# Two layers of attention and feed-forward on one core: residual bias, net inputs, and five other steps and transfers at other places of the plan

### What is the reference?

```
x = layernorm(x + attn0(x))        # 4 x 2048 tokens, width 256, 16 heads, random-feature attention
x = layernorm(x + ffn0(x))         # inputs and weights rounded to FP4 in blocks of 16; silu(gate) * up, down
x = layernorm(x + attn1(x))        # low-rank keys and values, rotation by the head's index, softmax
x = layernorm(x + moe(x))          # 8 experts, 2 per token, capacity 160, in 2 groups of 4096 tokens

attn0:  q, k, v = x @ W + b
        phi(z) = (exp(z @ orf.T / d_k**.25 - |z|**2 / (2 * sqrt(d_k))) + 1e-6) / sqrt(64)
        num = phi(q) @ (phi(k).T @ v);  den = phi(q) @ sum(phi(k));  out = num / den @ Wo.T + bo
```

### What was edited?

It moves steps in the plan; no instruction is added or taken away.

- For the last four chunks `res` goes from behind the second `pq` to behind the fourth, and the stream of the net's inputs gets empty entries, so that `qx`, `xa` and `xb` come later.
- `prep_order` puts two of the four `pv` behind the q half and two behind the k half.
- In phase 2a a background step follows two of three maxima, no longer one of two.
- The loads of experts 0, 1 and 2 go from the start of group 15 to its steps 8, 24 and 40; expert 3 and the gathers from step 52 to step 56.
- `fetch(13, 3)` goes from step 62 to step 57 of group 12.
- Of the first five `ys` of the last group, two go behind the second half's statistics and normalisation in the plan.

```diff
+WEIGHTS = {8: 0, 24: 1, 40: 2}
 def queries_order(b, chunks, stats):
-        yield [("pq", C, 0, 1), ("res", C)]
+        yield [("pq", C, 0, 1)] + ([("res", C)] if b < 3 else [])
         yield [("pq", C, 1, 0)]
         yield [("num", C, 0)]
-        yield [("pq", C, 1, 1)]
+        yield [("pq", C, 1, 1)] + ([("res", C)] if b == 3 else [])
 def inputs_order(G):
-    for step in (("qx", G), ("xa", G), ("xb", G, 0), ("xb", G, 1), ("xb", G, 2), ("xb", G, 3)):
-        yield [step]
+    yield from [[]] * 4
+    yield [("qx", G)]
+    yield [("xa", G)]
+    yield []
+    yield [("xb", G, 0), ("xb", G, 1)]
+    yield [("xb", G, 2)]
+    yield [("xb", G, 3)]
+    yield []
 def prep_order(b):
-        for w in "qk":
+        for i, w in enumerate("qk"):
             for ht in range(2):
                 yield [("pp", b, c, w, ht)]
             yield [("ps", b, c, w)]
-        for j in range(4):
-            yield [("pv", b, c, j)]
+            for j in range(2):
+                yield [("pv", b, c, 2 * i + j)]
 def final_order(g):
         yield [("gp", g, 0), ("gp", g, 1), ("yp", g, 0), ("yn", g, 0)]
-        yield [("ys", g, 0), ("yp", g, 1), ("yn", g, 1), ("ys", g, 1)]
+        yield [("ys", g, 0, 0, 3), ("yp", g, 1), ("yn", g, 1), ("ys", g, 0, 3, 5), ("ys", g, 1)]
 def make_plan():
-        if made % 2 == 0 and made > EARLY + 2 and ("mx", 0, 0) not in plan:
+        if made % 3 and made > EARLY + 2 and ("mx", 0, 0) not in plan:
             background()
...
-            if n == 15:
-                plan += [("we", e) for e in range(3)]
-        if n + 1 < 16 and st % 16 == FETCH:
+        if n == 15 and st in WEIGHTS:
+            plan.append(("we", WEIGHTS[st]))
+
+        if n + 1 < 16 and st % 16 == (9 if (n, st // 16) == (12, 3) else FETCH):
...
-        if step == 64 * 15 + 52:
+        if step == 64 * 15 + 56:
             plan.extend([("we", 3)] + [("gx", 0, b) for b in range(10)])
...
-        def ys(g, f):
+        def ys(g, f, a=0, z=5):
...
-            for b in range(5 * f, 5 * f + 5):
+            for b in range(5 * f + a, 5 * f + z):
```

### What does the profiler show before the change?

The page is one execution under the profiler, slowest core; times in us unless marked ns, Lnnn a source line. Parts: engine busy times, 40 slices in busy tenths (PEclk is TensorE's granted clock), DMA queues, the critical chain, the costliest instruction groups (busy, mean ns, idle before and its releaser), DMA issues.

```text
span 4569.3 us, 66262 instructions
## 1 busy us (share of the span) xinstructions
PE 4315.6 (94%) x25817; PEld 1642.9 (36%) x25820; DVE 3491.5 (76%) x3858; ACT 2811.9 (62%) x5305; POOL 978.9 (21%) x957
## 2 busy tenths in 40 slices
PE   8999789999989999999999999999999899999895
PEld 5555446656632222222222222222222232222385
DVE  3555789878887788887778888778888988888242
ACT  4333323333337788887777777777777667787621
POOL 3333433544222100001211111211111010100213
PEclk9999989999989999999999999999999999999997
DMA  3102000122123312113241221323221222122232
GB/s 111 35 29 66 19 11 14 51 81 73 69 73 117 97 69 69 43 68 102 91 138 54 85 77 59 131 80 106 81 70 71 60 67 70 62 71 81 77 113 52
DMA packets 230277, 330.49 MB, mean 72 GB/s; under 512 B 36870, under 2 KB 171464, under 8 KB 227912
## 3 DMA queue, kind: packets, MB, share of 16 engines
q1 hardware_dynamic: 227084, 318.40, 21.2%
q0 software_dynamic: 2880, 7.87, 0.9%
HBM read 218.71 MB, written 98.04 MB: 69 GB/s over the span
## 4 chain that ended last, share of the span: by engine, by line
PE 68%; DVE 11%; DMA 3%; POOL 2%; issue 2%; ACT 1%; SPq 1%; POOLq 0%; DVEq 0%; another core or an unknown queue 0%; ACTq 0%
PE ps L754 66%; DVE mx L1597 4%; PE ps L757 2%; DMA pk<-Ob 1%; DVE stat L1424 1%; DVE hn L1418 1%; DMA x2d<-eb 1%; DVE qs L1492 0%; DVE hn L1576 0%; DMA rd<-pk 0%; DVE hn L1571 0%; DMA KS<-kd 0%; SPq L2072 0%; DVE eb L1435 0%; DMA QS<-mrow 0%
## 5 line engine op out<-in xcount | busy, mean ns | idle before, releaser
L1597 DVE TENSOR_REDUCE mx<-ps 128x1 f32<-128x1024 f32 x2048 | 2407.6, 1220 | 421.8 <-PE ps L754 418.4
L1346 ACT ACTIVATE Pb<-ps 128x512 f32<-128x512 f32 x4096 | 2202.6, 597 | 518.8 <-PE ps L754 514.6
L754 PE MATMUL ps<-QS,KS 98*128 98x512 bf16 x4096 | 1249.8, 386 | 16.4 <-ACT Pb L1346 7.4
L754 PE MATMUL ps<-Pb,VA 128*32 128x512 f32 x8192 | 1094.2, 606 | 0.1
L754 PE MATMUL ps<-KM,QM 64*128 64x512 bf16 x4096 | 658.5, 388 | 52.2 <-DVE mx L1597 50.3
L754 PEld LDWEIGHTS ps<-QS,KS 98*128 98x128 bf16 x4096 | 260.2, 97 | 1086.2 <-ACT Pb L1346 902.0
L754 PEld LDWEIGHTS ps<-KM,QM 64*128 64x128 bf16 x4096 | 180.0, 93 | 607.3 <-issue 349.1
L754 PEld LDWEIGHTS ps<-Pb,VA 128*32 128x32 f32 x8192 | 161.2, 108 | 400.5 <-issue 399.5
L1901 POOL CAST mrow<-mres 16x128 bf16<-16x128 f32 x64 | 18.5, 288 | 1269.2 <-ACT mres L1182 1269.2
L754 PE MATMUL ps<-wdT,hT 128*128 128x256 f32 (+1 forms) x768 | 193.5, 394 | 15.8 <-DVE X L1582 14.3
L1504 DVE RECIPROCAL rB<-ps 128x512 f32<-128x512 f32 x28 | 94.0, 3358 | 106.8 <-PE ps L754 106.7
(11 more groups left out here) (235 smaller groups left out, 4340.0 us busy)
## 6 DMA issues: line engine op xcount, KB each, us to landing
QM<-qd SPq DMA_DIRECT2D x128, 256.0 KB
KM<-kd SPq DMA_DIRECT2D x128, 256.0 KB
qd<-parts SPq DMA_DIRECT2D x96, 256.0 KB, 2.7
kd<-parts SPq DMA_DIRECT2D x96, 256.0 KB, 2.8
QS<-qd SPq DMA_DIRECT2D x64, 384.0 KB
KS<-kd SPq DMA_DIRECT2D x64, 384.0 KB
vdr<-vst SPq DMA_DIRECT2D x64, 256.0 KB, 2.5
den<-rd SPq DMA_DIRECT2D x64, 256.0 KB
```

Of the source, the lines that this page charges most:

```text
L754: return eng.matmul(out, a, b, start=start, stop=stop, skip_group_check=skip)
L1346: eng.activation(Pb[(u - 1) % 9], o, ACT.Exp, bias=0.0, scale=0.25).then_inc(act_A, 1)
L1597: eng.tensor_reduce(mx4[qc % 2][:, 4 * i + q, h:h + 1], o, AX, ALU.max).then_inc(dve_D, 1)
```

### How long did it take before?

| | us |
|---|---|
| median of 3 runs | 4567.32 |
| lowest and highest run | 4562.08, 4573.17 |
| profiled execution, as timed | 4571.13 |
| its span, first to last instruction | 4569.3 |
| PE, DVE, ACT, POOL busy in it | 4315.6, 3491.5, 2811.9, 978.9 |

### Faster or slower?

The kernel now needs 0.88% less time.

The changed kernel takes 4526.44 us (median of 4 runs, 4521.56 to 4526.97), the kernel before 4564.7 us beside it (median of 4). The ratio is 0.9912, 95% interval 0.9896 to 0.9929: 40 us faster, between 32 and 47. The profiled execution took 4521.56 us (span 4519.8).

What follows compares the result with a forecast made beforehand. TensorE, busy for 94% of the span, was taken as the bound, with time to gain where it idles; 7.5 + 16 + 4 + 7.5 + 7 + 1.5 = 43.5 us off 4567.3 gave 4524 us, range 4510 to 4546.

Steps and rivals of the forecast that it cites:

- Phase 1: End of the first attention: fewer POOL passes meet DVE's squares and normalisations; 7.5 us gained, between 2 and 13.
- twelve passes, each met once, cost 12.6 us: Phase 1: stalls left from feature passes of 1.05 us, six per pair of chunks, against 20.1 us paid before.
- an SBUF-to-SBUF operation: Phase 1: such an operation of DVE and a pass of POOL were said to exclude each other.
- Feed-forward stage: Preparation order there: PE's waits on value and projection copies go, with the low clock behind; 16 us, between 6 and 19.
- Phase 2a: Run-up to the second attention's first scores: four more background steps before them; 4 us gained, between -3 and 8.
- taken out of the loop they give 8 us: Phase 2a: four steps of 1.98 us each leave the loop where PE is full; 4 us given back in the run-up.
- the new order costs and gains nothing: Second attention: preparation order has no effect, since PE has no gap beside these steps; size 0.
- fetch(13, 3): Start of group 13: keys issued earlier remove PE's 5.55 us wait and low clock behind it; 7.5 us, between 5.5 and 8.5.
- Weights: Group 15: spread expert loads remove waits behind late denominators, plus clock; 7 us, between 3 and 8.
- three times: Rival, group 15: each pair of weights delays a small transfer needed at once; 7 us not gained, 4531 us; chance 0.07.
- The end: Last stores: two issues fill POOL's 2.55 us wait for the second normalisation; 1.5 us gained, between 0 and 2.5.
- the signs that I had named: Right: squares some 16 us, first scores some 20 us earlier, named waits gone; wrong: PE waits on hn or X instead, others.

Runs made afterwards that it cites:

- prep_four: Kernel before with all four value tiles of a preparation chunk behind the q half, none behind the k half; one execution, 4560.7 us.
- third_alone: Kernel before with a background step behind two of three maxima in phase 2a, nothing else; 4575.9 us, ratio 1.0023.
- prep_alone: Kernel before with the new preparation order (two value tiles behind each half), nothing else; 4549.5 us, ratio 0.997.
- phase1_alone: Kernel before with the bias (res) and the net's inputs of phase 1 at their new places, nothing else; 4555.8 us, ratio 0.9975.
- late_alone: Kernel before with fetch(13, 3), the weights with the gathers, and the split of the last stores; 4551.0 us, ratio 0.9958.
- res_alone: Kernel before with only the bias (res) of the last four chunks behind the fourth feature pass; one run, 4572.4 us.

### Why was the prediction right, point by point?

The forecast was 43.5 us, the runs give 40 (32 to 47). That is closer than its terms deserve: two of them were wrong by 6 and 10 us, with opposite signs, so that the total came this close is in part luck.

**Phase 1: 7.5 forecast, 13.7 measured, outside its bounds of 2 to 13.** The mechanism held. The mis-sized term is "twelve passes, each met once, cost 12.6 us". Counted from the rows of after, what DVE still pays over undisturbed prices is 14.21 - 11.24 + 2.78 - 1.35 = 4.4 us in the first pair and 14.95 - 11.24 + 3.39 - 2.70 = 4.4 in the second, 8.8 us in place of 12.6 (and of 20.1 before). The rest came from a place that I had at nothing: DVE's wait ahead of an output, 2.84 us in the first pair of before, is 1.16 in after, and the five steps of `qx` take 3.5 us where the second group's took 4.0 among POOL's passes. The Trainium skill, SBUF — State Buffer (SBUF: two separate sides), says that the port pair which VectorE and GpSimd share is an exclusive lock, held for a whole instruction, also against a VectorE operation with two SBUF inputs; the squares' two prices agree with it. My "an SBUF-to-SBUF operation" was too wide: the reduction of `qx`, from SBUF to SBUF, begins inside a POOL pass in the kernel before and takes 1.21 us, as it does with POOL idle (1.22).

```profile
551.49 1.21 DVE L1410 TENSOR_REDUCE fs<-X 128x64 f32<-128x1024 f32 x1
```

```profile
550.11 1.93 POOL L1883 TENSOR_TENSOR fq<-fq,fs 128x1024 f32<-128x1024 f32 x1
```

**Feed-forward stage: 16 forecast, 15.0 measured.** PE's waits on copies are gone, and the waits on X rose from 7.8 to 10.7 us, as the windows that were full made likely. One reason was too narrow: `prep_four` shows that four value tiles between the halves do it as well as two and two.

**Phase 2a: +4 forecast, -5.8 measured by the marks, below its bound of -3.** The step that failed is to set "taken out of the loop they give 8 us" against the run-up alone. The run-up cost 5.1 us, near the 4 that I gave back. But groups 0 and 1 are no shorter: 381.4 us in the three profiles with the old fetch, 379.9 without the rule. What four steps less may give there goes again in new waits, 3.42 to 4.39 us for keys and 1.94 to 2.04 for the rows of R2, and in the low clock behind each. I had looked at what the four steps cost PE, and not at which steps come to stand ahead of the fetches on POOL and SP once the whole stream moves up by four. The same stall was in my own rows, at group 13, and the plan alone shows that a split lands on step 57. `third_alone`'s times, 6 to 15 us slower, make the loss rather larger than the marks do. In the same way "the new order costs and gains nothing" in the second attention was said of PE, where SP had to be asked. `prep_alone` bears it out without the rule of phase 2a; with the rule two value stores stand between the rows of R2 and the fetch, and the wait for keys is 4.16 and 4.39 us in the changed kernel for 3.42 in `third_alone`.

**fetch(13, 3): 7.5 forecast, 6.4 measured.** The wait of 4.8 to 5.6 us is there in all seven profiles without the edit and in none of the seven with it.

**Weights: 7 forecast, 8.4 measured, a little over the bound of 8.** The rival "three times" falls: PE waits neither for denominators nor for rows of R2 in group 15.

**The end: 1.5 forecast, 2.2 measured** in each of the seven. The Trainium skill, SBUF — State Buffer (SBUF: two separate sides, the box on the "DVE blocks DMA" trap), says that a VectorE operation in a two-port mode keeps GpSimd from writing descriptors, and I had worked out from it that nothing would be gained. One issue beside DVE's 1.79 us lasts 1.22 us and those behind it 0.97 to 0.98. But the first issue behind a computation on POOL takes 1.10 us with DVE idle too, so the delay is some 0.12 us, at most 0.25, and not the five normalisations' whole length. Here the measurement decides.

The deviations are 6.2 - 1.0 - 9.8 - 1.1 + 1.4 + 0.7 = -3.6 us. Of the signs that I had named, all of the right ones are there (14.95 us of squares for 16; first scores 24.7 us earlier for 20), and the first scores hid that the sum was made of other parts. Of the wrong ones one is there in part, the longer waits on X. That the keys would be late at another group was not among the signs.

What stays open: the 3 to 7 us of the early fetch for group 1 could not be measured as a whole, and how much the four steps less would give the loop without the new waits was not measured at all.

### What carries over to other kernels?

When a hand-made order shifts a whole stream by a few steps, look at every queue's order at the deadlines behind it, not only at the cost of the steps: here a split and its stores that slid ahead of a fetch, and a longer run-up, cost more than the steps saved. Edits that clear one engine of another's passes may be worth little alone and much together, since the passes that are left slide into the gap. And cut each span at the same marks over many profiles before a gain is put down to an edit.

### What did the runs show that I had not expected?

PE's clock falls at places where PE has no gap. In `phase1_alone`, group 0, the profile names no wait of PE from 1316 to 1450 us, and PE is busy through all of these windows, the first one at full speed, the next two not (their clock is a mean over the two levels):

```profile
1322.00:1327.00 5.00, 5.00 (x37) 2.02 (x36) 4.12 (x4) 3.36 (x7) 0.00 (x0) 1.00 0.01 3
1327.00:1332.00 5.00, 5.00 (x24) 1.17 (x24) 2.36 (x2) 2.49 (x6) 0.00 (x0) 0.68 0.00 0
...
1417.00:1422.00 5.00, 5.00 (x26) 0.74 (x25) 3.04 (x3) 3.54 (x8) 0.00 (x0) 0.66 0.27 108
```

Just ahead of each of the two falls stands a step `px`, sixteen products of 8 columns; the one of the second fall:

```profile
1414.40 1.95 PE L761 MATMUL ps<-wrc,x2T 128*128 128x8 f32 x16
```

So it is in groups 0 and 1 of all 14 profiles: where the granted clock falls there, more than 5 us behind the first score, it falls in or behind a wait of PE, or 1.1 to 1.5 us behind the end of a `px`. But only 14 of the 38 `px` there have a fall behind them, and in the profile of before none of three. So the place is the plan's, and whether a fall comes there is the execution's. With none of them groups 0 and 1 last 377.2 us (before), with three 381.8 (`late_alone`, the same plan there); in `res_alone`, with none but a stretch at the low clock just behind the first score, 380.3. The experts' stage lasts from 191.4 us at a mean granted clock of 0.98 to 202.7 at 0.92. So a single pair of profiles can miss an edit of 5 us or invent one.

Behind a gap the low clock can come late. Behind the 4.39 us of the changed kernel the next score products take 1.03 us. Behind the 3.42 us of `third_alone` they take 0.60, and only later ones 1.03; the window from 1537 to 1538 us has a granted clock of 0.50:

```profile
1538.66 1.03 PE L754 MATMUL ps<-QS,KS 98*128 98x512 bf16 x2
```
